# Attention's output parts are transposed instead of multiplied by a fold matrix, and GpSimd adds the four quarters and the partial sums

## The chip, the core and the metric

The kernel runs on one core of a Trainium2 chip. A core has five engines that run side by side: TensorE (PE in the profile, with its weight loads as PEld), VectorE (DVE), ScalarE (ACT), GpSimd (POOL) and SyncE (SP, which here only issues DMAs). They meet through semaphores: an instruction waits until a counter has reached a value, and another one raises it. The metric is the device time of one execution in microseconds (us).

## The reference

One transformer block with attention over a 48 by 48 grid of tokens (2304 tokens, 768 channels, 12 heads of 64), in float32. Cut to what matters here:

```python
qkv  = layernorm(x) @ qkv_w + qkv_b                  # then split into q, k, v per head
attn = einsum('bqc,bkc->bqk', q * scale, k)
attn = attn + rel_h[..., :, None] + rel_w[..., None, :]   # from q and the two tables of relative positions
attn = softmax(attn, axis=-1)
out  = einsum('bqk,bkc->bqc', attn, v)
x    = x + (out @ proj_w + proj_b)
return x + mlp(layernorm(x))
```

## The kernel before, in words

There are four stages: the product with `qkv_w`, attention, the projection with the second layernorm, and the MLP. The change touches attention alone, apart from one constant (`fold`) that is made early.

Numbers are split into a high and a low part (`_hi`, `_lo`), so that products of parts add up to more precise ones. Each head's `values` therefore hold 64 columns of high parts and 64 of low parts, and the product with the transposed probabilities has its 128 rows in two halves that must be added. That product is also made in two row halves of the TensorE array at once (`row_tiles`, 64 rows each), which write two banks of `out_ps`; these must be added as well. So each output number exists as four quarters.

Attention goes through 72 **groups** (12 heads times 6 chunks of 384 queries), numbered g, each of nine **steps** s = 0 to 8, and every engine has its own program of these steps, written out without a loop. A step of group g handles one score tile: 128 queries by 768 keys (`c = s % 3` picks the keys). In a step,

- POOL (`add_terms`) makes the bias of relative positions in one of three buffers, in two adds of 128x384. The profile calls these buffers `pr_o` (c = 0 and 1) and `bias` (c = 2). It may be ahead of DVE by as many buffers as there are: it waits for DVE's add of three steps ago (`added`).
- PE makes the scores, DVE adds the bias to them in two instructions (L910, it waits for `biased`) and keeps the lowest value (L925 after three steps).
- ACT takes the exponential (L972, three steps later), and its `accum_out` leaves a partial sum; there are three per query (`sums`).
- PE transposes the probabilities of an earlier step into `turn_ps` (11 steps later), ACT copies them to `pT_hi` (L951), DVE makes `pT_lo` (L921), and PE multiplies them by the values (13 steps later, L827).

The output of group g-2 is finished during group g. At s = 3 ACT copies the product to `oT` (L962, two instructions; it waits until the last product of g-2 is done). In s = 5, 6 and 7 PE multiplies a third of it by `fold` (two identity matrices above each other), which transposes it and adds the halves of high and low parts; ACT scales it by one over the sum (`rinv`) into `halves` (L956), and DVE's L921 of that step waits until ACT has done so. At the end of s = 8, behind that step's bias adds, POOL adds the two halves (`join`, L785, it waits for the third copy of ACT). SP then stores the result.

The sum over a group's three partial sums is taken by DVE at s = 4 of the next group (L928), its reciprocal at s = 5 (L933).

Of the kernel before, what the change touches and what calls it, by code (L numbers as in the profile page):

```python
# [14 lines left out]
P = 128  # L15
# [77 lines left out]
def phase_qkv(nc, io, con, scr, front):  # L93
# [11 lines left out]
    with ExitStack() as ctx:  # L105
# [102 lines left out]
        with nc.Block() as block:  # L208
# [299 lines left out]
            def _(v):  # L508
# [58 lines left out]

                def constants():
                    v.wait_ge(con["ident_done"], 1)
                    v.tensor_tensor(con["fold"][:, :], con["ident"][:, 0:HD], con["ident"][:, HD:P],  # L570
                                    ALU.add)
                    v.wait_ge(const_in, 16 * 4)
                    v.tensor_scalar(con["q_bias"][:, :], con["qk_b"][:, 0:KC], -SCALE, None, ALU.mult).then_inc(bias_done, 1)

                    used = slice(0, PAD + 2 * REL + 2)
                    for at in (slice(0, PAD), slice(PAD + REL, PAD + REL + 1), slice(PAD + 2 * REL + 1, PAD + 2 * REL + 2)):
                        v.memset(table[:, at], 0.0).then_inc(tab_step, 1)
                    v.wait_ge(table_in, 64)
                    v.wait_ge(tab_step, 3)
                    v.tensor_scalar(table[:, :], table[:, :], 1.0 / SCALE, None, ALU.mult).then_inc(tab_step, 1)  # L580
                    v.wait_ge(tab_step, 4)
                    v.tensor_copy(rel_parts[:, 0, used], table[:, :]).then_inc(tab_step, 1)
                    v.wait_ge(tab_step, 5)
                    v.tensor_tensor(rel_parts[:, 1, used], table[:, :], rel_parts[:, 0, used].bitcast(F32),
                                    ALU.subtract).then_inc(tab_step, 1)
# [59 lines left out]
def phase_attention(nc, io, con, scr, front, nxt):  # L645
# [8 lines left out]
    with ExitStack() as ctx:  # L654
# [10 lines left out]
        total = [n_.sb(f"total{i}", [P, 3]) for i in range(2)]  # L665
        rinv = [n_.sb(f"rinv{i}", [P, 3]) for i in range(2)]
        oT = [n_.sb(f"oT{i}", [P, 2, CH]) for i in range(2)]
        halves = n_.sb("halves", [P, 2, 3, HD])
        o = [n_.sb(f"o{i}", [P, 3, HD]) for i in range(2)]
        w_raw = n_.sb("pr_w_raw", [P, KC * C])  # L670
        score_ps = n_.ps("score_ps", [P, 2, 512])
# [10 lines left out]
        v_in = [n_.sem(f"at_v_in{i}") for i in range(3)]  # L682
        scored, added = ([n_.sem(f"at_{s}{i}") for i in range(2)] for s in ("scored", "added"))
        biased, lowered, exped = n_.sem("at_biased"), n_.sem("at_lowered"), n_.sem("at_exped")
        turned, hi_done, lo_done = n_.sem("at_turned"), n_.sem("at_hi_done"), n_.sem("at_lo_done")
        multiplied, oT_done, folded = n_.sem("at_multiplied"), n_.sem("at_oT_done"), n_.sem("at_folded")
        inverted, halved, normed = (n_.sem(f"at_{s}") for s in ("inverted", "halved", "normed"))
        rows_in = n_.sem("at_rows_in")
        o_out = [n_.sem(f"at_o_out{i}") for i in range(2)]

        def groups(eng, step):
# [16 lines left out]
        def none(g):  # L708
            return isinstance(g, int) and not 0 <= g < GROUPS

        with nc.Block() as block:
# [67 lines left out]
            @block.gpsimd  # L779
            def _(pool):  # L780
                def join(g, p):
                    pool.wait_ge(halved, 3 * (g - 1))
                    if not none(g - 4):
                        pool.wait_ge(o_out[p], 16 * ((g - 2) // 2))
                    pool.tensor_tensor(o[p][:, :, :], halves[:, 0, :, :], halves[:, 1, :, :], ALU.add).then_inc(normed, 1)  # L785

                def step(g, p, s):
                    if not none(g):
                        add_terms(g, p, s)
                    if s == 8 and not none(g - 2):  # L790
                        join(g, p)

                def add_terms(g, p, s):
                    n, qt, c = 9 * g + s, s // 3, s % 3
                    if s == 0:
                        pool.wait_ge(rel_in[p], 96 * (g // 2) + 96)
                    wait(pool, added[1], n - 2)
                    cols = relg[p][:, qt, GRID:2 * GRID].rearrange("p (a w) -> p a w", w=BW).unsqueeze(2)\
                        .to_broadcast([P, 3, BH, BW])
                    for half in range(2):  # L800
                        y0 = (2 * c + half) * BH
                        rows = relg[p][:, qt, y0:y0 + BH].unsqueeze(1).unsqueeze(3).to_broadcast([P, 3, BH, BW])
                        last = pool.tensor_tensor(  # L803
                            bias[c][:, half * CH:(half + 1) * CH].rearrange("p (a h w) -> p a h w", h=BH, w=BW),
                            rows, cols, ALU.add)
                    last.then_inc(biased, 1)

                groups(pool, step)

            @block.tensor  # L810
            def _(pe):
# [21 lines left out]
                def fold(g, p, s):  # L833
                    t = s - 5
                    pe.wait_ge(oT_done, 2 * (g - 1))
                    for a in range(2):
                        for r, rows in enumerate(row_tiles):
                            last = pe.matmul(turn_banks(g, s)[:, r, CH:CH + HD], oT[p][rows, a, t * P:(t + 1) * P],
                                             con["fold"][rows, :], start=(a == 0), stop=(a == 1))
                    last.then_inc(folded, 1)  # L840

                def turns(g, s, turn):
# [58 lines left out]
            @block.vector  # L901
            def _(v):
                def step(g, p, s):
                    n, qt, c = 9 * g + s, s // 3, s % 3
                    tile = 3 * p + qt
                    if not none(g):
                        v.wait_ge(biased, n + 1)
                        for j in range(2):
                            v.wait_ge(scored[j], n + 1)
                            v.tensor_tensor_reduce(  # L910
                                out=probs[tile][:, c * KEYS + j * CH:c * KEYS + (j + 1) * CH],
                                in0=score_ps[:, j, 0:CH], in1=bias[c][:, j * CH:(j + 1) * CH],
                                scale=1.0, scalar=HIGHEST, op0=ALU.add, op1=ALU.min,
                                accum_out=low[tile][:, 2 * c + j:2 * c + j + 1]).then_inc(added[j], 1)
                    turn = earlier(g, p, s, 11)
                    if turn:
                        g2, p2, u = turn
                        v.wait_ge(hi_done, 9 * g2 + u + 1)
                        if s in (5, 6, 7) and not none(g - 2):
                            v.wait_ge(halved, 3 * (g - 2) + s - 4)  # L920
                        v.tensor_tensor(pT_lo[u % 3][:, :, :], turn_banks(g, s)[:, :, 0:CH],  # L921
                                        pT_hi[u % 3][:, :, :].bitcast(F32), ALU.subtract).then_inc(lo_done, 1)
                    if c == 2 and not none(g):
                        v.wait_ge(added[1], n + 1)
                        v.tensor_reduce(lowest[tile][:, :], low[tile][:, :], axis=AX.X, op=ALU.min).then_inc(lowered, 1)  # L925
                    if s == 4 and not none(g - 1):
                        v.wait_ge(exped, 9 * g)
                        v.tensor_reduce(total[1 - p][:, :], sums[1 - p][:, :, :], axis=AX.X,  # L928
                                        op=ALU.add).then_inc(inverted, 1)
                    if s == 5 and not none(g - 1):  # L930
                        v.wait_ge(inverted, 2 * g - 1)
                        wait(v, halved, 3 * (g - 2))
                        v.reciprocal(rinv[1 - p][:, :], total[1 - p][:, :]).then_inc(inverted, 1)  # L933
                    if isinstance(g, int) and g == GROUPS and s >= 3:

                        at = slice((s - 3) * C, (s - 2) * C)
                        v.wait_ge(nxt["w_split"], s - 2)
                        v.tensor_tensor(nxt["w_lo"][:, at], w_raw[:, at],
                                        nxt["w_hi"][:, at].bitcast(F32), ALU.subtract).then_inc(nxt["w_lo_done"], 1)

                groups(v, step)

            @block.scalar
            def _(act):
                def step(g, p, s):
# [6 lines left out]
                    if s in (5, 6, 7) and not none(g - 2):  # L952
                        act.wait_ge(folded, 3 * (g - 2) + s - 4)
                        wait(act, normed, g - 2)
                        act.wait_ge(inverted, 2 * g - 2)
                        act.activation(halves[:, :, s - 5, :], turn_banks(g, s)[:, :, CH:CH + HD], ACT.Copy,  # L956
                                       scale=rinv[p][:, s - 5:s - 4]).then_inc(halved, 1)
                    if s == 3 and not none(g - 2):
                        act.wait_ge(multiplied, 9 * (g - 1))
# [500 lines left out]
def build(nc, io, out):  # L1460
    with ExitStack() as ctx:
        n = Names(nc, ctx)

        def dram(name, shape):
# [8 lines left out]
            "xT": dram("norm2_parts", (P, 2, KC, TOK)),  # L1473
        }
        con = {
            "ident": n.sb("ident", [P, P]), "fold": n.sb("fold", [P, HD]),
            "g1": n.sb("g1", [P, KC]), "b1n": n.sb("b1n", [P, KC]), "g2": n.sb("g2", [P, KC]), "b2n": n.sb("b2n", [P, KC]),
            "qk_b": n.sb("qk_b", [P, 2 * KC]), "q_bias": n.sb("q_bias", [P, KC]), "mlp_b1": n.sb("mlp_b1", [P, F // P]),
            "v_bias": n.sb("v_bias", [P, C]),
# [90 lines left out]
```

## Time and profile before

| | us |
|---|---|
| three runs | 2768.76, 2770.01, 2770.47 |
| median | 2770.01 |
| profiled execution, its own time | 2768.17 |
| its span on the core | 2766.6 |

| engine | busy us in the span | share |
|---|---|---|
| PE | 2697.3 | 97% |
| DVE | 1992.6 | 72% |
| ACT | 1527.2 | 55% |
| POOL | 1255.9 | 45% |

The shares are averages over stages that differ. Attention goes from about 425 to 1701 us. In the 40 slices of the profile (69 us each), PE, DVE and ACT are at nine tenths or more in all of attention and POOL at eight; in the MLP, from 1866 us on, PE alone is.

### The profile page before, as it was taken

Reading aid. Unit: us, or ns where it says so; the run is one execution under the profiler, and the core shown is the slowest. Engines: PE = TensorE matmul, PEld = TensorE weight load, DVE = VectorE, ACT = ScalarE, POOL = GpSimd, SP = SyncE. Lnnn points to the kernel's source line nnn. Section 1 sums busy time; section 2 is a strip of 40 time slices with the busy share of each in tenths; the row PEclk is TensorE's granted clock in tenths of the full one; section 3 lists DMA queues with packets and bytes.
Section 4 is the critical chain, followed back from the end, with each engine's and each line's share of the span. In section 5 each row is a group of like instructions: output and inputs, shape, how many; then the busy total and the mean of one; then the engine's idle time right before and its main releaser. Section 6 shows DMA issues by size and latency. Waiting matters only on the chain. (4 is left out here: it accounts for less than half of the span.)

```text
span 2766.6 us, 71088 instructions
## 1 busy us (share of the span) xinstructions
PE 2697.3 (97%) x26892; PEld 2611.3 (94%) x26892; DVE 1992.6 (72%) x4947; ACT 1527.2 (55%) x2964; POOL 1255.9 (45%) x1539
## 2 busy tenths in 40 slices
PE   6999998999999999999999998999999999999999
PEld 6999997999999999999999997899999999999999
DVE  7745557999999999999999996864443444444443
ACT  4421116999999999999999995432111111112110
POOL 3200107888888888888888883640000001000000
PEclk9999997999999999999999999999999999999999
DMA  4557784123123123133133123874111125111101
GB/s 156 197 175 246 227 246 132 49 64 73 47 66 74 45 68 74 42 71 73 40 73 72 41 50 111 273 232 160 52 51 35 34 85 205 51 34 35 50 18 52
DMA packets 274834, 268.13 MB, mean 97 GB/s; under 512 B 98240, under 2 KB 247232, under 8 KB 274432
## 3 DMA queue, kind: packets, MB, share of 16 engines
q1 hardware_dynamic: 265232, 223.13, 27.3%
q0 software_dynamic: 9328, 41.29, 4.7%
q8 instruction: 178, 2.92, 0.5%
q14 instruction: 96, 0.79, 0.1%
HBM read 172.36 MB, written 92.01 MB: 96 GB/s over the span
## 5 line engine op out<-in xcount | busy, mean ns | idle before, releaser
L827 PE MATMUL out_ps<-pT_hi,values 64*128 64x384 f32 x2592 | 733.2, 356 | 1.3 <-issue 0.8
L803 POOL TENSOR_TENSOR pr_o<-rel 128x384 f32<-128x384 f32 x864 | 700.3, 845 | 29.8 <-POOLq L208 25.2
L827 PE MATMUL out_ps<-pT_lo,values 64*128 64x384 f32 x2592 | 692.2, 334 | 0.0
L972 ACT ACTIVATE probs<-probs,lowest 128x768 f32<-128x768 f32 x648 | 610.3, 942 | 24.4 <-DVE lowest L925 18.6
L921 DVE TENSOR_TENSOR pT_lo<-turn_ps,pT_hi 128x768 fp32r<-128x768 f32 x648 | 618.3, 954 | 2.2 <-ACT pT_hi L951 2.2
L951 ACT ACTIVATE pT_hi<-turn_ps 128x768 fp32r<-128x768 f32 x648 | 525.5, 811 | 8.4 <-PE turn_ps L848 4.7
L910 DVE CUSTOM_DVE_ANT_0 probs<-score_ps,pr_o 128x384 f32<-128x384 f32 x864 | 454.4, 552 | 16.5 <-PE score_ps L818 7.2
L818 PE MATMUL score_ps<-keys,queries 64*128 64x384 f32 x1944 | 444.4, 357 | 10.3 <-PEq L208 6.2
L818 PE MATMUL score_ps<-keys 64*128 64x384 f32 x1944 | 442.9, 354 | 2.0 <-DVE low L910 0.7
L827 PEld LDWEIGHTS out_ps<-pT_lo,values 64*128 64x128 f32 x2592 | 427.1, 185 | 0.0
L848 PE MATMUL turn_ps<-ident,probs 64*128 64x64 f32 x7776 | 413.6, 223 | 1.7 <-DVE pT_lo L921 1.7
L827 PEld LDWEIGHTS out_ps<-pT_hi,values 64*128 64x128 f32 x2592 | 413.3, 185 | 1.9 <-issue 1.9
L848 PEld LDWEIGHTS turn_ps<-ident,probs 64*128 64x128 f32 x7776 | 371.3, 142 | 28.8 <-DVE pT_lo L921 3.6
L803 POOL TENSOR_TENSOR bias<-rel 128x384 f32<-128x384 f32 x432 | 354.5, 843 | 36.8 <-DVE low L910 36.8
L818 PEld LDWEIGHTS score_ps<-keys,queries 64*128 64x128 f32 x1944 | 316.9, 189 | 35.2 <-DVE low L910 15.0
L818 PEld LDWEIGHTS score_ps<-keys 64*128 64x128 f32 x1944 | 315.1, 187 | 24.2 <-DVE low L910 9.0
L1416 ACT ACTIVATE pr_o<-ml_h_ps,ml_b 128x384 f32<-128x384 f32 x96 | 55.7, 582 | 498.2 <-PE ml_h_ps L1234 498.1
L1337 POOL COPY ml_b<-mlp_b 128x3 f32<-128x3 f32 x16 | 5.5, 346 | 676.5 <-ACT pr_o L1416 663.8
L1449 DVE CAST ml_h_hi<-pr_o 128x384 fp32r<-128x384 f32 x144 | 52.3, 363 | 272.1 <-ACT pr_o L1416 272.1
L1438 DVE TENSOR_TENSOR ml_acc<-ml_acc,ml_o_ps 128x384 f32<-128x384 f32 x192 | 106.4, 554 | 192.1 <-PE ml_o_ps L1384 192.1
L367 PE MATMUL qkv_ps<-xT_hi,keys 128*128 (+1 forms) x864 | 232.9, 341 | 7.4 <-DVE keys L512 6.7
L910 DVE CUSTOM_DVE_ANT_0 probs<-score_ps,bias 128x384 f32<-128x384 f32 x432 | 228.0, 554 | 7.3 <-PE score_ps L818 4.4
(143 smaller groups left out, 5412.5 us busy)
## 6 DMA issues: line engine op xcount, KB each, us to landing
qk_parts<-qkv_parts SPq DMA_DIRECT2D x72, 384.0 KB, 2.7
ml_raw<-in_w_up SPq DMA_DIRECT2D x16, 1152.0 KB, 6.1
ml_raw<-in_w_down SPq DMA_DIRECT2D x16, 1152.0 KB, 5.5
rel_q<-qk_parts POOLq DMA_DIRECT2D x48, 288.0 KB, 4.3
v_parts<-qkv_parts SPq DMA_DIRECT2D x36, 384.0 KB, 3.2
queries<-qk_parts SPq DMA_DIRECT2D x72, 192.0 KB, 3.6
keys<-qk_parts SPq DMA_DIRECT2D x48, 288.0 KB, 5.1
keys<-qk_parts SPq DMA_DIRECT2D x72, 192.0 KB, 3.6
```

What stands on the lines that cost most here:

```text
L367: last = pe.matmul(ps[oc][:, 0:CH], wt[:, w0:w0 + P], xt[:, k, ds(ch * CH, CH)], start=(k == 0 and q == 0), stop=(k == KC - 1 and q == 2))
L803: last = pool.tensor_tensor(bias[c][:, half * CH:(half + 1) * CH].rearrange("p (a h w) -> p a h w", h=BH, w=BW), rows, cols, ALU.add)
L818: last = pe.matmul(score_ps[:, r, 0:CH], qg[p][rows, i % 2, at], keys[rows, key:key + CH], start=(i == 0), stop=(i == 2))
L827: last = pe.matmul(out_ps[:, r, 0:CH].rearrange("p (a c) -> p a c", a=2), values[rows, kt, :], part[rows, :, j // 2 * WIDE:(j // 2 + 1) * ...
L848: last = pe.transpose(turn_banks(g, s)[:, r, at:at + HD], probs[3 * p2 + t][rows, kt * P:(kt + 1) * P], con["ident"][rows, rows])
L910: v.tensor_tensor_reduce(out=probs[tile][:, c * KEYS + j * CH:c * KEYS + (j + 1) * CH], in0=score_ps[:, j, 0:CH], in1=bias[c][:, j * CH:(j ...
L921: v.tensor_tensor(pT_lo[u % 3][:, :, :], turn_banks(g, s)[:, :, 0:CH], pT_hi[u % 3][:, :, :].bitcast(F32), ALU.subtract).then_inc(lo_done, 1)
L951: act.activation(pT_hi[u % 3][:, :, :], turn_banks(g, s)[:, :, 0:CH], ACT.Copy).then_inc(hi_done, 1)
L972: act.activation(at, at, ACT.Exp, scale=-1.0, bias=lowest[tile][:, 0:1], accum_out=sums[p2][:, qt, c:c + 1]).then_inc(exped, 1)
L1416: act.activation(y[f][:, :], h_ps[f][:, 0:CH], ACT.Gelu, bias=b1[(j // 3) % 2][:, f:f + 1]).then_inc(gelu, 1)
L1438: v.tensor_tensor(at, at, o_ps[r % 3][:, 0:CH], ALU.add).then_inc(added, 1)
L1449: v.tensor_copy(h_hi[j % 2][:, f, :], y[f][:, :]).then_inc(hi_done, 1)
```

## The change

Four things are edited.

1. PE no longer multiplies by `fold`. It transposes the two parts (`a`) of each third beside each other, 64 columns apart, with the identity matrix, as it does with the probabilities. The high and low parts are not added by this.
2. ACT's copy takes 2x128 columns instead of 2x64, into `quarters`.
3. POOL's `join` is two adds: the two row halves (128x384), and then, behind a wait for that add, the two parts (128x192).
4. DVE's sum of the three partial sums is two small adds on POOL (`sum_up`, behind the bias adds of s = 6), again with a wait between them; DVE's reciprocal waits for the second.

```diff
                 def constants():
                     v.wait_ge(con["ident_done"], 1)
-                    v.tensor_tensor(con["fold"][:, :], con["ident"][:, 0:HD], con["ident"][:, HD:P],
-                                    ALU.add)
...
-        halves = n_.sb("halves", [P, 2, 3, HD])
+        quarters = n_.sb("quarters", [P, 2, 3, 2 * HD])
...
-                    pool.tensor_tensor(o[p][:, :, :], halves[:, 0, :, :], halves[:, 1, :, :], ALU.add).then_inc(normed, 1)
+                    pool.tensor_tensor(quarters[:, 0, :, :], quarters[:, 0, :, :], quarters[:, 1, :, :], ALU.add).then_inc(joined, 1)
+                    pool.wait_ge(joined, g - 1)
+                    pool.tensor_tensor(o[p][:, :, :], quarters[:, 0, :, 0:HD], quarters[:, 0, :, HD:2 * HD], ALU.add).then_inc(normed, 1)
+
+                def sum_up(g, p):
+                    pool.wait_ge(exped, 9 * g)
+                    wait(pool, inverted, g - 2)
+                    pool.tensor_tensor(total[1 - p][:, :], sums[1 - p][:, :, 0], sums[1 - p][:, :, 1], ALU.add).then_inc(totalled, 1)
+                    pool.wait_ge(totalled, 2 * g - 1)
+                    pool.tensor_tensor(total[1 - p][:, :], total[1 - p][:, :], sums[1 - p][:, :, 2], ALU.add).then_inc(totalled, 1)
 
                 def step(g, p, s):
                     if not none(g):
                         add_terms(g, p, s)
+                    if s == 6 and not none(g - 1):
+                        sum_up(g, p)
                     if s == 8 and not none(g - 2):
                         join(g, p)
...
                     for a in range(2):
                         for r, rows in enumerate(row_tiles):
-                            last = pe.matmul(turn_banks(g, s)[:, r, CH:CH + HD], oT[p][rows, a, t * P:(t + 1) * P],
-                                             con["fold"][rows, :], start=(a == 0), stop=(a == 1))
+                            last = pe.transpose(turn_banks(g, s)[:, r, CH + a * HD:CH + (a + 1) * HD],
+                                                oT[p][rows, a, t * P:(t + 1) * P], con["ident"][rows, rows])
...
-                    if s == 4 and not none(g - 1):
-                        v.wait_ge(exped, 9 * g)
-                        v.tensor_reduce(total[1 - p][:, :], sums[1 - p][:, :, :], axis=AX.X,
-                                        op=ALU.add).then_inc(inverted, 1)
                     if s == 5 and not none(g - 1):
-                        v.wait_ge(inverted, 2 * g - 1)
+                        v.wait_ge(totalled, 2 * g)
...
-                        act.wait_ge(inverted, 2 * g - 2)
-                        act.activation(halves[:, :, s - 5, :], turn_banks(g, s)[:, :, CH:CH + HD], ACT.Copy,
+                        act.wait_ge(inverted, g - 1)
+                        act.activation(quarters[:, :, s - 5, :], turn_banks(g, s)[:, :, CH:CH + 2 * HD], ACT.Copy,
                                        scale=rinv[p][:, s - 5:s - 4]).then_inc(halved, 1)
```

What stands on POOL from s = 7 of one group to the first steps of the next, in the kernel before, in program order; brackets name the semaphores that a row waits for (`at_added1` is DVE's add of three steps ago, `at_halved` ACT's copy, `at_rel_in0` the loaded terms):

```order
L803 TENSOR_TENSOR bias<-rel 128x384 [waits at_added1]
L803 TENSOR_TENSOR bias<-rel 128x384
L785 TENSOR_TENSOR o<-halves 128x192 [waits at_o_out1,at_halved]
L803 TENSOR_TENSOR pr_o<-rel 128x384 [waits at_added1,at_rel_in0]
L803 TENSOR_TENSOR pr_o<-rel 128x384
```

And in the changed kernel, from the bias adds of s = 6 on:

```order
L813 TENSOR_TENSOR pr_o<-rel 128x384 [waits at_added1]
L813 TENSOR_TENSOR pr_o<-rel 128x384
L791 TENSOR_TENSOR total<-sums 128x3 [waits at_inverted,at_exped]
L793 TENSOR_TENSOR total<-total,sums 128x3 [waits at_totalled]
L813 TENSOR_TENSOR pr_o<-rel 128x384 [waits at_added1]
L813 TENSOR_TENSOR pr_o<-rel 128x384
L813 TENSOR_TENSOR bias<-rel 128x384 [waits at_added1]
L813 TENSOR_TENSOR bias<-rel 128x384
L784 TENSOR_TENSOR quarters<-quarters 128x384 [waits at_o_out1,at_halved]
L786 TENSOR_TENSOR o<-quarters 128x192 [waits at_joined]
L813 TENSOR_TENSOR pr_o<-rel 128x384 [waits at_added1,at_rel_in0]
L813 TENSOR_TENSOR pr_o<-rel 128x384
```

Between ACT's third copy and the first bias of the next group there now stand two adds and a wait of POOL for itself, where there was one add; the small adds stand between the biases of s = 6 and s = 7.

On DVE, steps s = 4 and 5 of a group in the kernel before (L910 is shown as ISA, with the read of its accumulator behind it):

```order
L921 TENSOR_TENSOR pT_lo<-turn_ps,pT_hi 128x768 [waits at_hi_done]
L928 TENSOR_REDUCE total<-sums 128x3 [waits at_exped]
L910 ISA probs,low<-score_ps,bias 128x384 [waits at_scored0,at_biased]
L910 ISA low 128x1
L910 ISA probs,low<-score_ps,bias 128x384 [waits at_scored1]
L910 ISA low 128x1
L921 TENSOR_TENSOR pT_lo<-turn_ps,pT_hi 128x768 [waits at_halved,at_hi_done]
L925 TENSOR_REDUCE lowest<-low 128x1 [waits at_added1]
L933 RECIPROCAL rinv<-total 128x3 [waits at_halved,at_inverted]
```

And in the changed kernel:

```order
L931 TENSOR_TENSOR pT_lo<-turn_ps,pT_hi 128x768 [waits at_hi_done]
L920 ISA probs,low<-score_ps,bias 128x384 [waits at_scored0,at_biased]
L920 ISA low 128x1
L920 ISA probs,low<-score_ps,bias 128x384 [waits at_scored1]
L920 ISA low 128x1
L931 TENSOR_TENSOR pT_lo<-turn_ps,pT_hi 128x768 [waits at_halved,at_hi_done]
L935 TENSOR_REDUCE lowest<-low 128x1 [waits at_added1]
L939 RECIPROCAL rinv<-total 128x3 [waits at_halved,at_totalled]
```

The reduction has gone, and the reciprocal waits for POOL's second small add.

## Rows read from the trace of the kernel before

**Rows 1.** Attention by windows: us, then PE, PEld, DVE, ACT, POOL busy, PEclk

```profile
460.00:1676.00 1216.00, 1213.53 (x18084) 1147.02 (x18080) 1209.66 (x3506) 1155.70 (x2243) 1049.40 (x1328) 1.00 0.25 59
```

**Rows 2.** Who waited for whom, 500 to 1650 us: total, times, longest

```profile
POOL o L785 <- ACT halves L956: 121.2, 66, 1.9
ACT oT L962 <- PE out_ps L827: 43.3, 67, 0.8
```

**Rows 3.** Timeline of VectorE, one group: start, us, instruction

```profile
999.73 0.55 DVE L910 CUSTOM_DVE_ANT_0 probs<-score_ps,pr_o 128x384 f32<-128x384 f32 x1
...
1001.55 0.55 DVE L910 CUSTOM_DVE_ANT_0 probs<-score_ps,pr_o 128x384 f32<-128x384 f32 x1
...
1009.00 0.15 DVE L928 TENSOR_REDUCE total<-sums 128x3 f32<-128x9 f32 x1
...
1011.17 0.17 DVE L933 RECIPROCAL rinv<-total 128x3 f32<-128x3 f32 x1
...
1014.30 0.09 DVE L910 DVE_READ_ACCUMULATOR2_ANT low<- 128x1 f32 x1
...
1017.05 0.55 DVE L910 CUSTOM_DVE_ANT_0 probs<-score_ps,pr_o 128x384 f32<-128x384 f32 x1
```

**Rows 4.** Timeline of TensorE, same group: two steps with a fold, one without

```profile
1009.56 0.60 PE L838 MATMUL turn_ps<-fold,oT 64*128 64x64 f32 x7
...
1011.60 0.60 PE L838 MATMUL turn_ps<-fold,oT 64*128 64x64 f32 x7
...
1013.63 0.53 PE L848 MATMUL turn_ps<-ident,probs 64*128 64x64 f32 x9
...
1015.31 0.66 PE L848 MATMUL turn_ps<-ident,probs 64*128 64x64 f32 x12
```

**Rows 5.** Timeline of ScalarE, same group

```profile
1005.60 0.87 ACT L962 ACTIVATE oT<-out_ps 128x384 f32<-128x384 f32 x2 [0.64 <-PE out_ps L827]
...
1009.83 0.96 ACT L972 ACTIVATE probs<-probs,lowest 128x768 f32<-128x768 f32 x1
...
1010.75 0.83 ACT L951 ACTIVATE pT_hi<-turn_ps 128x768 fp32r<-128x768 f32 x1
...
1011.68 0.97 ACT L972 ACTIVATE probs<-probs,lowest 128x768 f32<-128x768 f32 x1
...
1012.72 0.81 ACT L951 ACTIVATE pT_hi<-turn_ps 128x768 fp32r<-128x768 f32 x1
...
1013.42 0.36 ACT L956 ACTIVATE halves<-turn_ps,rinv 128x128 f32<-128x128 f32 x1
```

**Rows 6.** Timeline of GpSimd, same group

```profile
1010.40 1.64 POOL L803 TENSOR_TENSOR bias<-rel 128x384 f32<-128x384 f32 x2 [0.47 <-DVE low L910]
1013.87 0.61 POOL L785 TENSOR_TENSOR o<-halves 128x192 f32<-128x192 f32 x1 [1.83 <-ACT halves L956]
1014.42 3.24 POOL L803 TENSOR_TENSOR pr_o<-rel 128x384 f32<-128x384 f32 x4
```

**Rows 7.** Groups of instructions by line: busy us, mean ns, idle before

```profile
L951 ACT ACTIVATE pT_hi<-turn_ps 128x768 fp32r<-128x768 f32 x648 | 525.5, 811 | 8.4 <-PE turn_ps L848 4.7
L956 ACT ACTIVATE halves<-turn_ps,rinv 128x128 f32<-128x128 f32 x216 | 81.6, 378 | 1.3 <-PE turn_ps L838 1.2
L962 ACT ACTIVATE oT<-out_ps 128x384 f32<-128x384 f32 x144 | 62.8, 488 | 47.5 <-PE out_ps L827 47.5
```

**Rows 8.** GpSimd operations by source line: ns min/median/max

```profile
L785 POOL TENSOR_TENSOR o<-halves x72: 588/597/846, 475.9 to 1699.0; 128x192 f32<-128x192 f32 x72
L318 POOL TENSOR_TENSOR keys<-qkv_raw,keys x6: 992/994/1310, 10.3 to 26.5; 128x384 fp32r<-128x384 f32 x6
L1337 POOL COPY ml_b<-mlp_b x16: 180/377/379, 1869.7 to 2632.9; 128x3 f32<-128x3 f32 x16
```

**Rows 9.** Timeline of GpSimd, projection: a start behind its own result

```profile
1717.40 0.60 POOL L1094 DMA_DIRECT2D x_plus_b<-pr_acc  x1 [0.30 <-POOL pr_acc L1092]
```

**Rows 10.** Timeline of TensorE after the last group

```profile
1696.65 1.83 PE L838 MATMUL turn_ps<-fold,oT 64*128 64x64 f32 x24 [1.05 <-ACT oT L962]
```

More of the change, by code:

```diff
@@ L684, in phase_attention @@
         biased, lowered, exped = n_.sem("at_biased"), n_.sem("at_lowered"), n_.sem("at_exped")
+        totalled = n_.sem("at_totalled")
         turned, hi_done, lo_done = n_.sem("at_turned"), n_.sem("at_hi_done"), n_.sem("at_lo_done")
@@ L687, in phase_attention @@
         inverted, halved, normed = (n_.sem(f"at_{s}") for s in ("inverted", "halved", "normed"))
-        rows_in = n_.sem("at_rows_in")
+        rows_in, joined = n_.sem("at_rows_in"), n_.sem("at_joined")
         o_out = [n_.sem(f"at_o_out{i}") for i in range(2)]
@@ L1475, in build @@
         con = {
-            "ident": n.sb("ident", [P, P]), "fold": n.sb("fold", [P, HD]),
+            "ident": n.sb("ident", [P, P]),
             "g1": n.sb("g1", [P, KC]), "b1n": n.sb("b1n", [P, KC]), "g2": n.sb("g2", [P, KC]), "b2n": n.sb("b2n", [P, KC]),
```

## The prediction

> **What bounds the kernel now.** I read the windows first, since the change lies in attention alone. There PE, DVE and ACT are busy for 1213.5, 1209.7 and 1155.7 of 1216 us and POOL for 1049.4, with the granted clock at full speed [rows 1]. So no engine is simply the bound, and what counts is which wait closes a loop. The table of waits shows the reader where the slack is: POOL waits 121.2 us in 66 groups, 1.84 us a group, for ACT's third `halves` copy, and ACT waits 43.3 us, 0.65 a group, for PE before `oT` [rows 2]. Then I took one group from the timelines and put the engines beside each other.
>
> DVE starts the group at 999.73 and the next at 1017.05: 17.32 us, and there are 72 groups. Its steps take 1.82 us where nothing holds it (999.73 to 1001.55) [rows 3]. PE's steps with a fold take 2.04 us (1009.56 to 1011.60), the one behind them, without a fold, 1.68 (1013.63 to 1015.31) [rows 4]. So in s = 5 to 7 PE paces DVE, elsewhere DVE paces PE.
>
> A second way round the group is nearly as long. From DVE's first add to ACT's `oT` at 1005.60 are 5.87 us; from there ACT works through two copies, four exponentials, four `pT_hi` and three `halves`, and ends the third `halves` at 1013.42 + 0.36 = 1013.78, which is 8.18 [rows 3, 5]. POOL starts the join 0.09 later, at 1013.87; 0.55 later, at 1014.42, it starts the next group's bias adds [rows 6]. Four of these take 3.24 and two 1.64 [rows 6], so one alone lasts 0.84 and each further one adds 0.80; the two of s = 0 are done at 1016.07, 1.65 after 1014.42. DVE needs them at 1017.05. So 5.87 + 8.18 + 0.09 + 0.55 + 1.65 = 16.34, and this loop has 0.98 us to spare in 17.32. Whatever makes it more than 0.98 longer sets the time of the group, and part of the change lies in it.
>
> **The change part by part.**
>
> *PE.* A fold is four products, which the trace shows as eight rows (seven of one row and one behind) and which cost a step 2.04 - 1.68 = 0.36 us. Four transposes take their place. Nine transposes of that size are 0.53 us from the first start to the last end, twelve are 0.66 [rows 4], so each further one is 0.043 and four are 0.17, 0.19 less in each of three steps. PE's step becomes 1.85, hardly more than DVE's 1.82. That takes nearly 0.6 us out of the first loop and one thing out of the second: in the last fold step ACT's `pT_hi` comes 1.04 after the exponential (1011.68 to 1012.72), elsewhere 0.92 (1009.83 to 1010.75) [rows 5]; those 0.12 were PE's lateness and go.
>
> *DVE.* The reduction (0.15) goes at 1009.00 [rows 3], from a step in which DVE is not in the second loop.
>
> *ACT.* The copy has 256 columns for 128. From `oT` (384 columns, 488 ns) to `pT_hi` (768, 811 ns) a column costs 0.84 ns [rows 7], so 378 ns become 485, and three copies are 0.32 longer. ACT does not wait anywhere else between `oT` and the third copy, so 8.18 becomes 8.18 - 0.12 + 0.32 = 8.38.
>
> *POOL's join.* The first add is 128x384 of plain float32. The nearest row is L318, 994 ns (992 at least) for that size, with a rounded output; the present join has half the columns in 597 [rows 8], the bias adds the same columns in 0.84, but read repeated elements. I take 0.99. Ends: 0.80 (as the bias adds follow each other) and 1.31, the slowest L318 (its range is 0.99 to 1.31). Then POOL waits for its own add. No row has one add waiting for another; POOL starts 0.09 after ACT's end [rows 6] and 0.30 after its own result where it issues a DMA [rows 9]. I take 0.08, ends 0 and 0.30. The second add is of the present join's size, so 0.55 to the next start. Sum: 0.99 + 0.08 + 0.55 = 1.62 for 0.55; ends 1.35 and 2.16.
>
> Adds on POOL without a wait start 0.05 before the one ahead of them ends (0.80 apart, 0.84 long), and I let the join lose that, since its second half waits. The Trainium skill (GPSIMD Engine Reference, Instruction dispatch) says that POOL's cores go on to the next instruction without waiting for each other, and that only a wait on the semaphore stands behind the work of all eight. By that rule the loss is right and may be larger where the cores are apart; if the overlap were kept after all, the sum below would be 9 us lower. No run here shows it.
>
> *POOL's small adds.* Two adds of three columns each with a wait between them. The nearest row is the copy of 128x3: 180 to 379 ns [rows 8]. With a wait of 0.08 to 0.30 this is 0.44 to 1.06. What hides it: behind s = 6 POOL has 0.47 of waiting for DVE and 1.83 for ACT before the join [rows 6]. Nor is DVE's reciprocal held: it came at 1011.17, and POOL had ended s = 6 some 2.8 us before it (its wait of 0.47 began at 1009.93, behind 1.6 us of s = 7). In the changed kernel POOL starts a group about 1 us later against DVE, so 0.8 is left at the dear end. If that cover went, each 0.1 us would be 7 us in all.
>
> *SP.* The store of a group is issued 1.2 us later and the loads of the next terms stand behind it, but these are for a group that begins 17 us later; nothing.
>
> *The sum.* The second loop becomes 5.87 + 8.38 + 0.09 + 1.62 + 1.65, and 0.07 for DVE to start behind POOL (like ACT to POOL): 17.68. The other ways round are shorter. DVE's `pT_lo` of s = 7 waits for the third copy, and from its start at 1014.30 to the next group at 1017.05 are 2.75 [rows 3]: 5.87 + 8.38 + 0.07 + 2.75 = 17.07. POOL's own work is 18 x 0.80 + 1.62 + 0.75 = 16.8. So a group takes 17.68 for 17.32, +0.36, in the 69 groups (2 to 70) that have a join in front of another group's bias: +24.8 us. After the last group the join is 1.07 and the copy 0.11 longer, and 12 of the 24 fold rows in 1.83 us [rows 10] go, -0.9: +0.3. That makes 2768.2 + 25.1 = 2793.3 for the profiled execution; the median of the runs is 1.8 above that, so **2795**.
>
> **The rivals.**
>
> *POOL is dearer than I take it.* The first add at 1.31, or the wait at 0.30, or both: the join is 1.84 to 2.16, a group 17.90 to 18.22, the time 2810 to 2832. For it: one L318 did take 1.31, and a wait of POOL for itself took 0.30 at L1094. Against it: L318's median is its minimum, and a DMA's issue is not an add.
>
> *The join stays hidden, and the kernel is faster.* The place is POOL between ACT's third copy and the bias of s = 0; the point is a join of 17.32 - 5.87 - 8.38 - 0.09 - 1.65 - 0.07 = 1.26. Below 1.01 for the whole join, the way through `pT_lo` takes over: 17.07, -0.25 in 69 groups, 2753. For it: PE gets 0.57 and DVE 0.15 us of work less a group, and both are over 99% busy [rows 1]. Against it: the second add alone takes 0.55 today, and the first has twice its columns. The Trainium skill (Perfetto Trace Analysis, Optimizing Scalar/DVE Operations) says that where DVE is saturated, handing work to GpSimd can make sense, and in the same place that the two share a port, so that it may not help. By its first half this rival would come true.
>
> *No change.* A join of 1.18 to 1.34: 2765 to 2775. It would need the first add to be as cheap as the bias adds or cheaper and no wait to be seen; the cheap end of my sum, 1.35, falls just outside.
>
> *The edit on PE does nothing,* because the four transposes cost what the fold did: then ACT keeps its 0.12 and the time is 8 us above mine, 2803; the eight rows are then sixteen or as long as before.
>
> **How the numbers follow.** A measurement here tells a change from none at about 0.2%, 5.5 us. I give the forecast (join 1.4 to 1.8, 2780 to 2808, with the rival on PE inside it) 0.64, the dear join 0.18, no change 0.07, faster 0.11. So slower is 0.82. The range reaches from 2776, the cheap end of the join, to 2828, which leaves out the corner where all of POOL's prices are at their dear end.
>
> **What would show it.** In the profile of after: PE's fold rows halved, and no step of PE above 1.9 us without a wait; the copies at 0.48; a POOL add of 128x384 at about 1 us, the next 0.08 behind its end; a new wait of DVE's L920 for POOL once a group, 0.5 to 0.7 us long (17.68 - 17.07); POOL's wait for ACT's copies smaller, but still there; groups of 17.7. The prediction is wrong if DVE does not wait for POOL at s = 0, or if the path from `oT` to the third copy is not 8.4 us.

## The result, and the profile after

The changed kernel takes 2795.85 us (median of five runs, 2794.48 to 2799.17) and the kernel before 2769.76 (2767.62 to 2770.47): a ratio of 1.0099, 95% interval 1.0085 to 1.0113. It is slower by 26 us; 2795 had been predicted.

The windows of attention after, with the columns of [rows 1]:

```profile
460.00:1676.00 1216.00, 1176.19 (x16887) 1064.94 (x16885) 1170.95 (x3367) 1147.27 (x2196) 1119.64 (x1508) 1.00 0.25 59
```

PE and DVE, which had no idle time to speak of before, now idle for 40 and 45 of 1216 us, at the same clock; POOL alone is busier. Work was taken off the two full engines, and they wait. The table of waits, 500 to 1650 us, says for whom:

```profile
POOL quarters L784 <- ACT quarters L962: 79.7, 65, 1.3
PEld score_ps L828 <- issue: 43.0, 65, 0.7
ACT oT L968 <- PE out_ps L837: 41.3, 65, 0.7
PE score_ps L828 <- DVE low L920: 35.8, 64, 0.6
DVE probs L920 <- POOL pr_o L813: 28.9, 64, 0.5
```

Of these rows, three are new or have grown from next to nothing: the last one, in which DVE waits 0.45 us once a group for POOL's bias, and the two of PE at `score_ps`. PE's wait for DVE's add (L920) follows from DVE's: both go when POOL's join is moved, below. POOL's wait for ACT's third copy [rows 2] has shrunk from 1.84 to 1.23 us a group and is still there, so POOL is not short of time as a whole: it waits, and a moment later it is waited for.

One group from DVE's timeline (the page's reads of accumulators left out):

```profile
1012.53 0.56 DVE L920 CUSTOM_DVE_ANT_0 probs<-score_ps,pr_o 128x384 f32<-128x384 f32 x1 [0.45 <-POOL pr_o L813]
...
1026.94 0.96 DVE L931 TENSOR_TENSOR pT_lo<-turn_ps,pT_hi 128x768 fp32r<-128x768 f32 x1
...
1029.64 0.15 DVE L935 TENSOR_REDUCE lowest<-low 128x1 f32<-128x6 f32 x1
1030.25 0.56 DVE L920 CUSTOM_DVE_ANT_0 probs<-score_ps,pr_o 128x384 f32<-128x384 f32 x1 [0.46 <-POOL pr_o L813]
```

ACT, the same group:

```profile
1018.41 0.87 ACT L968 ACTIVATE oT<-out_ps 128x384 f32<-128x384 f32 x2 [0.61 <-PE out_ps L837]
...
1022.75 0.96 ACT L978 ACTIVATE probs<-probs,lowest 128x768 f32<-128x768 f32 x1
...
1024.71 0.98 ACT L978 ACTIVATE probs<-probs,lowest 128x768 f32<-128x768 f32 x1
...
1025.63 0.84 ACT L957 ACTIVATE pT_hi<-turn_ps 128x768 fp32r<-128x768 f32 x1
1026.32 0.52 ACT L962 ACTIVATE quarters<-turn_ps,rinv 128x256 f32<-128x256 f32 x1
1026.68 0.99 ACT L978 ACTIVATE probs<-probs,lowest 128x768 f32<-128x768 f32 x1
```

POOL, the same group:

```profile
1022.05 0.18 POOL L791 TENSOR_TENSOR total<-sums 128x3 f32<-128x3 f32 x1
1022.32 0.19 POOL L793 TENSOR_TENSOR total<-total,sums 128x3 f32<-128x3 f32 x1
1022.47 1.64 POOL L813 TENSOR_TENSOR pr_o<-rel 128x384 f32<-128x384 f32 x2
1024.06 1.64 POOL L813 TENSOR_TENSOR bias<-rel 128x384 f32<-128x384 f32 x2
1026.92 1.02 POOL L784 TENSOR_TENSOR quarters<-quarters 128x384 f32<-128x384 f32 x1 [1.21 <-ACT quarters L962]
1028.02 0.60 POOL L786 TENSOR_TENSOR o<-quarters 128x192 f32<-128x192 f32 x1
1028.58 3.23 POOL L813 TENSOR_TENSOR pr_o<-rel 128x384 f32<-128x384 f32 x4
```

The reader can walk round the loop: DVE's first add at 1012.53, ACT's `oT` 5.88 later at 1018.41, the end of the third copy at 1026.84 (8.43), POOL's join 0.08 later, its next bias 1.66 after that, and DVE's next first add at 1030.25, 1.67 later. 5.88 + 8.43 + 0.08 + 1.66 + 1.67 = 17.72 us. Such a walk always adds up to the group; that nothing in it is spare shows in its last link. POOL's two bias adds of s = 0 end at about 1030.22, and DVE's add starts 0.03 behind them. It does so in each of the groups 5 to 68, where in the kernel before it came 0.98 or more behind them.

PE, in the third of the places of that group where a fold stood:

```profile
1024.00 0.34 PE L848 MATMUL turn_ps<-ident,oT 64*128 64x64 f32 x4
1024.17 0.53 PE L858 MATMUL turn_ps<-ident,probs 64*128 64x64 f32 x12
```

The four transposes take 0.17 us to the next instruction, four rows in place of eight.

### The profile page after: what moved, and what is told of

Its sections match the earlier page's. It is cut to its first block and busy times, and to the rows that moved or that the text cites. A ratio compares the mean times of both kernels' runs of the same rounds, so it can differ in the third digit from the quotient of the medians.

```text
span 2794.2 us, 69574 instructions
## 1 busy us (share of the span) xinstructions
PE 2682.0 (96%) x26028; PEld 2548.8 (91%) x26028; DVE 1976.7 (71%) x4874; ACT 1543.7 (55%) x2964; POOL 1350.7 (48%) x1755
## 5 line engine op out<-in xcount | busy, mean ns | idle before, releaser
L837 PE MATMUL out_ps<-pT_hi,values 64*128 64x384 f32 x2592 | 753.1, 356 | 1.3 <-issue 0.8
L837 PE MATMUL out_ps<-pT_lo,values 64*128 64x384 f32 x2592 | 675.1, 335 | 0.0
L978 ACT ACTIVATE probs<-probs,lowest 128x768 f32<-128x768 f32 x648 | 626.3, 967 | 13.6 <-DVE lowest L935 13.5
L957 ACT ACTIVATE pT_hi<-turn_ps 128x768 fp32r<-128x768 f32 x648 | 541.2, 835 | 28.7 <-PE turn_ps L858 21.9
L920 DVE CUSTOM_DVE_ANT_0 probs<-score_ps,pr_o 128x384 f32<-128x384 f32 x864 | 443.2, 550 | 44.2 <-POOL pr_o L813 36.8
L828 PE MATMUL score_ps<-keys 64*128 64x384 f32 x1944 | 433.1, 353 | 21.3 <-DVE low L920 20.5
L837 PEld LDWEIGHTS out_ps<-pT_hi,values 64*128 64x128 f32 x2592 | 429.1, 185 | 1.9 <-issue 1.9
L837 PEld LDWEIGHTS out_ps<-pT_lo,values 64*128 64x128 f32 x2592 | 408.0, 185 | 0.0
L858 PE MATMUL turn_ps<-ident,probs 64*128 64x64 f32 x7776 | 388.8, 224 | 3.0 <-DVE pT_lo L931 3.0
L858 PEld LDWEIGHTS turn_ps<-ident,probs 64*128 64x128 f32 x7776 | 325.9, 139 | 52.6 <-DVE pT_lo L931 22.1
L920 DVE CUSTOM_DVE_ANT_0 probs<-score_ps,bias 128x384 f32<-128x384 f32 x432 | 221.9, 551 | 4.4 <-PE score_ps L828 4.2
```

Of the source, the lines that this page charges most:

```text
L828: last = pe.matmul(score_ps[:, r, 0:CH], qg[p][rows, i % 2, at], keys[rows, key:key + CH], start=(i == 0), stop=(i == 2))
L837: last = pe.matmul(out_ps[:, r, 0:CH].rearrange("p (a c) -> p a c", a=2), values[rows, kt, :], part[rows, :, j // 2 * WIDE:(j // 2 + 1) * ...
L858: last = pe.transpose(turn_banks(g, s)[:, r, at:at + HD], probs[3 * p2 + t][rows, kt * P:(kt + 1) * P], con["ident"][rows, rows])
L920: v.tensor_tensor_reduce(out=probs[tile][:, c * KEYS + j * CH:c * KEYS + (j + 1) * CH], in0=score_ps[:, j, 0:CH], in1=bias[c][:, j * CH:(j ...
L957: act.activation(pT_hi[u % 3][:, :, :], turn_banks(g, s)[:, :, 0:CH], ACT.Copy).then_inc(hi_done, 1)
L978: act.activation(at, at, ACT.Exp, scale=-1.0, bias=lowest[tile][:, 0:1], accum_out=sums[p2][:, qt, c:c + 1]).then_inc(exped, 1)
```

## The experiments

The theory under test is the loop: DVE's first add, ACT's third copy, POOL's join, the bias of s = 0, DVE's next first add. Its rivals are that POOL has too much work in all, that ACT's longer copies hold DVE through `pT_lo`, and that POOL and DVE get in each other's way. Each run was timed against the kernel before on the same chip; all times are medians in us, and ratios are to the kernel before. That kernel's own median was 2767.5 to 2769.8 on these chips, so runs from different chips are best compared by their ratios.

| run | expected by the loop | measured | ratio, 95% interval |
|---|---|---|---|
| small adds alone | 2764 to 2771 | 2769.4 | 0.9998, 0.9989 to 1.0008 |
| quarters alone | 2793 to 2799 | 2795.9 | 1.0095, 1.0078 to 1.0112 |
| join behind the next bias | 2760 to 2768 | 2757.8 | 0.9956, 0.9939 to 0.9973 |
| one more add in the join | 2811 to 2818 | 2816.2 | 1.0166, 1.0149 to 1.0183 |
| kernel before, long join | 2778 to 2786 | 2779.7 | 1.0046, 1.0030 to 1.0063 |
| copies a step later | 2738 to 2748 | 2743.7 | 0.9917, 0.9900 to 0.9934 |
| kernel before, join moved | 2766 to 2772 | 2767.6 | 1.0000, 0.9991 to 1.0010 |
| join moved, sum on DVE | 2755 to 2761 | 2759.3 | 0.9968, 0.9957 to 0.9979 |
| kernel before, products and copies later | 2762 to 2769 | 2756.9 | 0.9958, 0.9941 to 0.9975 |

**The two halves of the change, apart.** The kernel before with the sum on POOL:

```diff
+                    if s == 6 and not none(g - 1):
+                        sum_up(g, p)
...
-                    if s == 4 and not none(g - 1):
-                        v.wait_ge(exped, 9 * g)
-                        v.tensor_reduce(total[1 - p][:, :], sums[1 - p][:, :, :], axis=AX.X,
-                                        op=ALU.add).then_inc(inverted, 1)
```

> The kernel before with edit 4 alone (POOL takes the sum of the partial sums; fold, copies and join as before). The loop theory (ACT's third copy, POOL's join, the bias of s = 0, DVE's first add): that loop has 0.9 us to spare in the kernel before and the two small adds, about 0.45 us with their wait, stand in POOL's waiting time; DVE gives up 0.15 us a group in a step in which PE paces it. 2764 to 2771 us. The rival that POOL's total work sets the time: 69 groups by up to 0.45 us, 2771 to 2800.

And the changed kernel with those lines the other way round:

> The changed kernel with edit 4 undone (DVE reduces the partial sums again; transposes, copies of 256 columns and the join of two adds stay). The loop theory: POOL's small adds are not in the loop, and DVE has a wait of 0.45 us a group that takes the reduction: 2793 to 2799, as the changed kernel. The rival that POOL's total work sets the time: POOL has 0.42 us less a group, 2764 to 2772.

They measure 2769.4 and 2795.9: the sum's move costs nothing and gives nothing, and the quarters alone cost all that the change costs. In the second, POOL does two adds a group less and its wait for ACT grows to 1.65 us a group, while DVE waits as long for POOL as in the changed kernel:

```profile
POOL quarters L783 <- ACT quarters L956: 107.3, 65, 1.8
...
DVE probs L910 <- POOL pr_o L803: 29.0, 63, 0.5
```

So POOL's total work is not the cause.

**The join out of the loop.** All the work stays; only its place in POOL's program changes:

```diff
+                    if s == 0 and not none(g - 3):
+                        join(g - 1, 1 - p)
-                    if s == 8 and not none(g - 2):
+                    if s == 8 and g == GROUPS + 1:
                         join(g, p)
```

> The changed kernel with the join moved on POOL from behind the bias of s = 8 to behind the bias of s = 0 of the next group; all the work stays. The loop theory: the join is out of the loop, DVE's wait of 0.45 us at s = 0 goes in 69 groups, 31 us: 2760 to 2768, a little under the kernel before, with the next limit the way through ACT's copies and pT_lo (17.1 to 17.3 us a group). The rivals (POOL's total work, ACT's longer copies, or POOL and DVE in each other's way): nothing moves, 2793 to 2799.

2757.8, 2 us under the lower end of what was expected: 38 us less than the changed kernel and 12 less than the kernel before. The next bias no longer stands behind the join (POOL's timeline):

```profile
1005.54 1.63 POOL L815 TENSOR_TENSOR bias<-rel 128x384 f32<-128x384 f32 x2
1007.67 1.64 POOL L815 TENSOR_TENSOR pr_o<-rel 128x384 f32<-128x384 f32 x2 [0.50 <-DVE low L922]
1009.43 1.03 POOL L784 TENSOR_TENSOR quarters<-quarters 128x384 f32<-128x384 f32 x1
1010.53 0.60 POOL L786 TENSOR_TENSOR o<-quarters 128x192 f32<-128x192 f32 x1
```

The `pr_o` at 1007.67 is the bias of the next group's s = 0. It is done by 1009.31, and DVE wants it at 1012.21, a spare of 2.9 us. What now holds DVE is ACT's copies, through `pT_lo`: the third copy ends at 1009.36 and `pT_lo` starts 0.09 later (ACT's row, then DVE's; the table of waits does not list a wait under 0.15 us):

```profile
1008.84 0.52 ACT L964 ACTIVATE quarters<-turn_ps,rinv 128x256 f32<-128x256 f32 x1
```

```profile
1009.45 0.96 DVE L933 TENSOR_TENSOR pT_lo<-turn_ps,pT_hi 128x768 fp32r<-128x768 f32 x1
...
1012.21 0.55 DVE L922 CUSTOM_DVE_ANT_0 probs<-score_ps,pr_o 128x384 f32<-128x384 f32 x1
...
1017.74 0.55 DVE L922 CUSTOM_DVE_ANT_0 probs<-score_ps,pr_o 128x384 f32<-128x384 f32 x1
```

The gain is a little more than expected, 38 for 31, because the wait of 0.45 in the table understates what it costs. It counts from the end of the reduction ahead of it in the changed kernel (1029.64 + 0.15), while an unheld add starts before that end: in this run 0.06 behind the reduction's start (1012.15 to 1012.21). So the add came 0.55 late (1030.25 for 1029.70), and 69 x 0.55 is 38.

The third rival, POOL and DVE in each other's way, has no sign in the pages either: DVE's `pT_lo` takes 955 ns in the changed kernel for 954 before, its adds 550 for 552, and POOL's bias adds 841 for 845.

**The slope and the spare.** One more small add inside the join of the changed kernel:

```diff
                     pool.tensor_tensor(quarters[:, 0, :, :], quarters[:, 0, :, :], quarters[:, 1, :, :], ALU.add).then_inc(joined, 1)
-                    pool.wait_ge(joined, g - 1)
+                    pool.wait_ge(joined, 2 * g - 2)
+                    pool.tensor_tensor(spare[:, :], spare[:, :], spare[:, :], ALU.add).then_inc(joined, 1)
+                    pool.wait_ge(joined, 2 * g - 1)
...
+                pool.memset(spare[:, :], 0.0).then_inc(joined, 1)
+                pool.wait_ge(joined, 1)
```

> The changed kernel with one more add of 128x3 on an unused tile between the two adds of the join, behind a wait and with a wait behind it (0.27 us from start to start, as the two small adds of the sum). The loop theory: each us in the join is a us of the group, 69 x 0.27 = 19 us: 2811 to 2818. If the join has slack, or ACT's copies through pT_lo set the group: 2794 to 2800.

And the join of the kernel before made as long as the changed kernel's:

```diff
+                    pool.tensor_tensor(halves[:, :, :, :], halves[:, :, :, :], ones[:, :].rearrange("p (t d) -> p t d", d=HD)
+                                       .unsqueeze(1).to_broadcast([P, 2, 3, HD]), ALU.mult).then_inc(joined, 1)
+                    pool.wait_ge(joined, g)
                     pool.tensor_tensor(o[p][:, :, :], halves[:, 0, :, :], halves[:, 1, :, :], ALU.add).then_inc(normed, 1)
...
+                pool.memset(ones[:, :], 1.0).then_inc(joined, 1)
+                pool.wait_ge(joined, 1)
```

> The kernel before with a 128x384 multiplication by ones in front of POOL's join, and a wait for it: the join is as long as that of the changed kernel (1.65 us for 0.55), while the fold, the copies and DVE's sum stay. The loop theory: 16.34 + 1.10 + 0.07 = 17.51 us a group for 17.35, 69 x 0.16 + 1 = 12 us: 2778 to 2786. The rival that ACT's longer copies or POOL's total work (16.1 of 17.3 us) set the time: 2768 to 2773.

In the changed kernel, the small add starts 0.27 before what follows it, and the kernel takes 20 us more: all of it shows, in each group (17.98 us by the mean of 69 groups, for 17.72).

```profile
1015.62 1.01 POOL L785 TENSOR_TENSOR quarters<-quarters 128x384 f32<-128x384 f32 x1 [1.21 <-ACT quarters L967]
1016.71 0.19 POOL L787 TENSOR_TENSOR spare<-spare 128x3 f32<-128x3 f32 x1
1016.98 0.60 POOL L789 TENSOR_TENSOR o<-quarters 128x192 f32<-128x192 f32 x1
```

In the kernel before, a join 1.10 us longer costs 12 us (2779.7 for 2767.5). One of them falls behind the last group, the rest is 0.16 a group: 0.94 falls into spare time, close to the 0.98 of [rows 3, 5, 6] less the 0.07 for DVE's start. The table of waits hides this wait of DVE, for it is short, but the timelines show it (POOL, then DVE):

```profile
1003.74 3.24 POOL L807 TENSOR_TENSOR pr_o<-rel 128x384 f32<-128x384 f32 x4
```

```profile
1005.21 0.15 DVE L931 TENSOR_REDUCE lowest<-low 128x1 f32<-128x6 f32 x1
1005.42 0.56 DVE L916 CUSTOM_DVE_ANT_0 probs<-score_ps,pr_o 128x384 f32<-128x384 f32 x1
```

DVE's add starts 0.21 behind the reduction's start, where an unheld one starts 0.07 behind it, and again 0.03 behind the end of POOL's bias, in all of the groups 5 to 68. ACT's copies are the short ones here, so the longer join alone is enough to close the loop; the longer copies, 0.25 on the way from `oT` to the third one, then add theirs in the changed kernel.

**The place, in the kernel before.** The one-add join behind the next bias, with the same lines as above:

> The kernel before with its one-add join moved behind the bias of s = 0 of the next group, as in the run before with the changed kernel. The loop theory: the join had 0.9 us to spare there, so nothing moves: 2766 to 2772. If moving the join is worth something by itself (POOL's order, SP's stores): 2755 to 2765.

2767.6, ratio 1.0000: where the loop has spare time, cutting it is worth nothing. The 12 us that the changed kernel with a moved join is ahead are therefore owed to what the change took off, and not to the move alone.

**Is the sum's move worth something once the join is out?**

> The changed kernel with the join behind the next group's first bias and with edit 4 undone (DVE takes the sum at s = 4 again). The loop theory: DVE waits for ACT's first copy at s = 5 anyway, which takes up the 0.15 us: 2755 to 2761, as with the sum on POOL. If DVE's own work sets the group once the join is out: 69 x 0.15, 2765 to 2771.

2759.3 against 2757.8, with intervals of the ratio that overlap, where 10 us were at stake: no. A group takes 17.18 us by the mean in both. DVE waits at s = 5 for ACT's first copy, and the reduction at s = 4 fits in front of it.

**A version that beats both kernels.** The copies one step later, so that ACT has one more step without a copy in which to catch up with DVE, and the join behind the second bias:

```diff
-                    t = s - 5
+                    t = s - 6
...
-                    folds = s in (5, 6, 7) and not none(g - 2)
+                    folds = s in (6, 7, 8) and not none(g - 2)
...
+                    if s == 1 and not none(g - 3):
+                        join(g - 1, 1 - p)
-                    if s == 8 and not none(g - 2):
+                    if s == 8 and g == GROUPS + 1:
...
```

> The changed kernel with the transposes and copies of the output in s = 6, 7 and 8 instead of 5, 6 and 7, and the join behind the bias of s = 1 of the next group. The loop theory: the join is out of the loop, and what then holds DVE is its pT_lo waiting for the copies; ACT gains 0.21 us a step on DVE where it has no copy, so one more such step in front of the copies leaves DVE waiting about 0.3 us a group in place of 0.55: 16.9 to 17.0 us a group, 2738 to 2748. If DVE's waits for the copies cost nothing once the join is out: as the run with the join behind the next bias, 2754 to 2762.

2743.7: 0.83% under the kernel before and, by the ratios (0.9917 and 1.0099), some 50 us under the changed kernel. A group takes 16.96 us by the mean, for 17.18 with the join moved alone. The table of waits (500 to 1650 us) has no row of DVE's that comes back in every group, and POOL's wait for ACT is down to 0.26 us a group. DVE is still held a little: of the three `pT_lo` that wait for a copy, the last two start 0.10 behind its end, too short a wait for the table.

```profile
ACT oT L970 <- PE out_ps L839: 31.3, 68, 0.6
PEld score_ps L830 <- DVE low L922: 15.8, 68, 0.2
POOL quarters L784 <- ACT quarters L964: 15.7, 61, 3.7
```

**What the transposes are worth.** The same two moves in the kernel before, with its fold matrix, its one-add join and DVE's sum:

> The kernel before (fold, one-add join, sum on DVE) with the two moves of the last but one run: products and copies of the output in s = 6 to 8, the join behind the bias of s = 1 of the next group. It tells what the transposes themselves are worth. By my account PE paces the three steps with a fold (2.04 us for DVE's 1.82), wherever they stand: 17.25 to 17.35 us a group, 2762 to 2769. If the fold never held the group and the moves alone made the gain: 2744 or less, since ACT's copies are shorter here.

This expectation missed: 2756.9, 5 us under its lower end. PE's steps with a fold are as long as I had them (2.11 and 2.06 from fold to fold, 2.04 to the transposes behind the third):

```profile
1003.34 0.56 PE L850 MATMUL turn_ps<-ident,probs 64*128 64x64 f32 x10
...
1005.00 0.69 PE L840 MATMUL turn_ps<-fold,oT 64*128 64x64 f32 x8
...
1007.11 0.61 PE L840 MATMUL turn_ps<-fold,oT 64*128 64x64 f32 x8
...
1009.17 0.59 PE L840 MATMUL turn_ps<-fold,oT 64*128 64x64 f32 x8
...
1011.21 0.53 PE L850 MATMUL turn_ps<-ident,probs 64*128 64x64 f32 x11
```

but the group is shorter than if they all came through, 17.18 us by the mean for 17.35 in the kernel before: the moves are worth 12 us without the transposes, and the transposes, with all that came with them, about 12 on top (ratios 0.9958 and 0.9917). Since the moved join alone gave nothing, the first 12 come from standing a step later. The rows show where: the step ahead of the first fold now takes PE 1.66 us (1003.34 to 1005.00), 0.16 less than DVE's 1.82, so PE gets ahead there. In the kernel before, the first fold follows at once on the step in which PE waits for `oT`, and there is no such step between the two. That this 0.16 is the whole of the 0.17 is argued from the rows; no run tried it by itself.

## Why the prediction was right, step by step

The sum came within 1 us of the median, and its terms can be laid beside the trace. The loop and its wait were the ones forecast. That it came so close is partly luck: ACT's way came out 0.05 us a group longer than forecast, the join 0.04 longer and the stretch from POOL's next bias to DVE 0.05 shorter (1.67 for 1.65 + 0.07, since DVE starts 0.03 behind POOL), and each 0.05 is worth over 3 us.

- *PE.* Four transposes at 0.17 us: measured 0.17 (1024.00 to 1024.17). ACT's last `pT_hi` comes 0.92 after its exponential (1024.71 to 1025.63), so PE's lateness of 0.12 went, as said.
- *ACT.* A copy of 0.485 us: the page's group has 0.503, and from the copy's start to the next exponential 0.36 (1026.32 to 1026.68 in the timeline) for 0.25. The way from `oT` to the third copy's end is 8.43 for 8.38.

```profile
L962 ACT ACTIVATE quarters<-turn_ps,rinv 128x256 f32<-128x256 f32 x216 | 108.4, 503 | 0.6 <-PE turn_ps L848 0.5
...
L784 POOL TENSOR_TENSOR quarters<-quarters 128x384 f32<-128x384 f32 x72 | 73.3, 1018 | 103.1 <-ACT quarters L962 103.1
```

- *The join.* 0.99 + 0.08 + 0.55 = 1.62: measured 1.02 + 0.08 + 0.56 = 1.66. The nearest row, a plain 128x384 add in another stage (994 ns [rows 8]), was the right one to go by, and the bias adds with their repeated elements, the cheap end, were not. The wait for POOL's own result costs what a wait for ACT costs; the 0.30 of the DMA issue does not apply.
- *The small adds.* 0.42 us from the start of the first to the next bias (1022.05 to 1022.47), under the cheap end of 0.44, and nobody waits for them. The first run alone shows that they are hidden in the kernel before, the second that they are in the changed one.
- *The group.* 17.68 predicted, 17.72 measured. Over all groups the mean from one first add to the next is 17.72 for 17.35, and 69 x 0.37 is 25.5 of the 26 us.
- *The way through `pT_lo`.* 17.07 predicted, with 2.75 us from its start in s = 7 to the next group (the first row below, of the kernel before). With the join moved it shows by itself: 17.16 from 1000.58 to 1017.74 in that run's DVE timeline (the second row). The 0.09 more is mostly the copies (0.05) and DVE's start behind ACT (0.09 for 0.07). DVE's wait for POOL was therefore less than the 0.61 that the two sums gave: 0.55 by its late start, 0.45 as the table counts it.

```profile
1014.30 0.95 DVE L921 TENSOR_TENSOR pT_lo<-turn_ps,pT_hi 128x768 fp32r<-128x768 f32 x1
```

```profile
1000.58 0.55 DVE L922 CUSTOM_DVE_ANT_0 probs<-score_ps,pr_o 128x384 f32<-128x384 f32 x1
```

- *What was not needed for the forecast but was said on the way:* that PE paces DVE in all of s = 5 to 7 and that its saving takes nearly 0.6 us out of the first loop. That was too much, because ACT takes PE's place: with its longer copies a step of ACT is 1.96 and 1.97 us (the exponentials at 1022.75, 1024.71 and 1026.68), DVE's `pT_lo` starts 0.10 behind the end of the third copy (1026.84 to 1026.94), and PE, which waits for `pT_lo`, is no faster. So the sign of no step of PE above 1.9 us without a wait does not decide anything: the step from 1024.00 to 1026.01 is 2.01 long, but ends on a short wait for `pT_lo`. Three steps of 1.97 for 2.04 are 0.21 us a group. The last run agrees: with the loop through POOL out of the way, transposes and longer copies together were worth about 12 us, 0.17 a group.

Of the rivals, the dear join fell with the first add of 1.02 and the 0.08 behind it, the hidden join with the new wait of DVE, no change with a join of 1.66 (it needed at most 1.34), and the edit on PE that does nothing with the 0.17. The rule of the Trainium skill (GPSIMD Engine Reference, Instruction dispatch) on adds that wait for each other agrees with the rows here: behind a wait, POOL starts 0.08 after the add ahead of it ends, and without one about 0.05 before.

## What to carry to other kernels

An engine with 1.2 us of waiting in a group can still stand in the loop that sets the time: look at what stands behind the wait in its program, and who waits for that. Where an in-order engine both waits late for one partner and serves another, put what nobody is waiting for behind what somebody needs. Here that was a join moved by two instructions, worth 38 us. Before work is moved off a full engine, add up the loop that the work joins; its spare time (0.9 us here) and the price of the move (1.3) decide, and the shares of busy time do not.

## What the runs showed of the hardware that was not expected

- POOL pays little for waiting on itself: 0.08 us between the end of one add and the start of the next that needs it, also for adds of three columns (0.27 from start to start, 0.19 long). Before, the only row of the kind showed 0.30 [rows 9].
- POOL's 128x384 float32 add is 1.02 us where it reads two plain tiles and 0.84 where both inputs repeat elements. A multiplication of the same size in which one input repeats a row of 192 elements took 1.02 as well (the long join in the kernel before):

```profile
1002.09 1.02 POOL L786 TENSOR_TENSOR halves<-halves,ones 128x384 f32<-128x384 f32 x1 [1.40 <-ACT halves L962]
1003.19 0.60 POOL L789 TENSOR_TENSOR o<-halves 128x192 f32<-128x192 f32 x1
```

- A float32 product on PE with 64 rows and 64 columns shows as two rows and a transpose of that size as one, and eight rows of the one kind cost a step 0.36 us (2.04 for 1.68, [rows 4]) where four of the other took 0.17.
